# Moving the maxima steps of a batch one slot later in a software-pipelined cross attention

### Which function is being tuned?

```python
def _L0_xattn_ref(query, key, value, mask, Wq, bq, Wk, bk, Wv, bv, Wo, bo):
    B, S, D, H = (2, 256, 128, 16)
    DH = D // H
    q = _split_heads(query @ Wq.T + bq)
    k = _split_heads(key @ Wk.T + bk)
    v = _split_heads(value @ Wv.T + bv)
    scores = jnp.einsum('bhqd,bhkd->bhqk', q, k) / math.sqrt(DH)
    scores = jnp.where(mask[:, None, :, :], scores, jnp.float32(1e-09))
    attn = jax.nn.softmax(scores, axis=-1)
    x = jnp.einsum('bhqk,bhkd->bhqd', attn, v)
    x = x.transpose(0, 2, 1, 3).reshape(query.shape[0], -1, H * DH)
    return x @ Wo.T + bo

x = x + _L0_xattn_ref(_layernorm(x), ctx_1024, ctx_1024, mask, ...)
x = x + _L0_attn_ref(_layernorm(x), ...)
x = x + _L0_ffn_ref(_layernorm(x), ...)
```

### Which lines change?

The table says in which slot, counted from a batch's first tile, each of its 16 maxima steps is done. Before, step 0 stood at offset -18 and 16 steps filled 12 slots; after, they fill 11, from -17 on. No other table is changed; the split of the maxima stays at -6 and the m_rows product at -5.

```diff
-MAX_AT = {-18: (0,), -17: (1, 2), -16: (3,), -15: (4,), -14: (5,), -13: (6,), -12: (7, 8), -11: (9,), -10: (10,),
-          -9: (11,), -8: (12, 13), -7: (14, 15)}
+MAX_AT = {-17: (0, 1), -16: (2,), -15: (3,), -14: (4,), -13: (5,), -12: (6, 7), -11: (8,), -10: (9,), -9: (10, 11),
+          -8: (12, 13), -7: (14, 15)}
```

### What does the profiler show before the change?

One profiled execution on the slowest core, in us unless ns is written; L12 is line 12 of the kernel. 1 busy time (PEld: TensorE's weight loads), 2 busy tenths in 40 slices (PEclk: granted clock), 3 DMA queues, 4 the chain that ended last, 5 costly groups with the idle time before them and its releaser, 6 DMA issues. The chain is left out here.

```text
span 1215.8 us, 41433 instructions
## 1 busy us (share of the span) xinstructions
PE 1085.0 (89%) x18314; PEld 723.9 (60%) x18314; DVE 805.1 (66%) x1435; ACT 642.5 (53%) x774; POOL 526.9 (43%) x630
## 2 busy tenths in 40 slices
PE   4489899999999999999999999997575699999996
PEld 2245566666665566666665666665444567777775
DVE  7878677887887777888787878884369841111115
ACT  5226556666666666666666666656352133333331
POOL 8786444555465544564555455620375310000001
PEclk8669999999999999999999999998887889999999
DMA  6966765665667555665666566540100000000001
GB/s 250 290 193 194 228 188 197 194 199 170 196 179 216 167 188 181 190 192 192 182 186 195 192 180 198 158 125 3 38 1 0 1 1 18 18 18 17 17 18 35
DMA packets 62865, 164.24 MB, mean 135 GB/s; under 512 B 7904, under 2 KB 18784, under 8 KB 62560
## 3 DMA queue, kind: packets, MB, share of 16 engines
q1 hardware_dynamic: 62688, 161.64, 42.8%
HBM read 117.88 MB, written 43.54 MB: 133 GB/s over the span
## 5 line engine op out<-in xcount | busy, mean ns | idle before, releaser
L620 ACT ACTIVATE probs<-score 128x1024 f32<-128x1024 f32 (+1 forms) x416 | 426.0, 1024 | 257.1 <-PE score L822 254.3
L654 DVE TENSOR_REDUCE mx<-maxps 128x2 f32<-128x802 f32 (+1 forms) x512 | 486.1, 985 | 89.5 <-PE maxps L804 87.9
L839 PE MATMUL pvps<-probs,v 128*17 128x128 f32 x6656 | 228.2, 276 | 0.6 <-issue 0.6
L521 POOL CAST kparts<-kf 128x400 bf16<-128x400 f32 (+1 forms) x128 | 68.0, 531 | 319.5 <-ACT kf L584 314.9
L822 PEld LDWEIGHTS score<-qc,kst 64*128 64x128 bf16 x6656 | 123.3, 96 | 127.2 <-ACT probs L620 82.5
L822 PE MATMUL score<-qc,kst 64*128 64x64 bf16 x6656 | 173.0, 192 | 24.0 <-ACT probs L620 19.7
L804 PE MATMUL maxps<-kst,qc 64*64 64x401 bf16 (+1 forms) x2048 | 172.5, 359 | 20.2 <-DVE mx L654 12.8
L839 PEld LDWEIGHTS pvps<-probs,v 128*17 128x17 f32 x6656 | 163.6, 98 | 13.0 <-issue 1.0
L1462 DVE SCALAR_TENSOR_TENSOR acc<-ps_dn,swe,acc 128x128 f32<-128x128 f32 x128 | 36.0, 344 | 171.9 <-PE ps_dn L1500 154.3
L1396 ACT ACTIVATE hT<-ps_up 128x512 f32<-128x512 f32 x128 | 76.0, 598 | 139.2 <-PE ps_up L1511 139.0
L789 PE MATMUL misc<-wv,ctxT 128*128 128x128 f32 (+1 forms) x832 | 130.1, 297 | 2.5 <-DVE v L684 1.4
(11 more groups left out here) (171 smaller groups left out, 702.4 us busy)
## 6 DMA issues: line engine op xcount, KB each, us to landing
kst<-k_scr SPq DMA_DIRECT2D x192, 400.2 KB, 4.3
k_scr<-kparts SPq DMA_DIRECT2D x32, 1200.8 KB, 5.1
ctxT<-in_ctxT SPq DMA_DIRECT2D x32, 800.5 KB, 6.7
kst<-in_mask SPq DMA_DIRECT2D x1, 3202.0 KB, 13.3
q_scr<-qc SPq DMA_DIRECT2D x6, 384.0 KB, 7.0
qc<-q_scr SPq DMA_DIRECT2D x6, 384.0 KB, 7.3
wup<-in_w_up SPq DMA_DIRECT2D x8, 256.0 KB, 2.7
wdn<-in_w_dn SPq DMA_DIRECT2D x8, 256.0 KB, 3.0
```

The lines of the kernel that those rows point to most:

```text
L620: nc.scalar.activation(probs[tile % NPR][0:n, :], score[0:n, :, :].rearrange("k a c -> k (a c)"), ACT.Exp).then_inc(exp_done, 1)
L654: nc.vector.tensor_reduce(mx2[:, chunk, 2 * quad:2 * quad + 2], maxps[s % 2][:, :, 0:MCH[chunk][1]], AX.X, ALU.max).then_inc(max_red, 1)
L839: last = nc.tensor.matmul(pvps[32 * g:32 * g + VW, r * P:(r + 1) * P], v[p][0:n, t, pair, :], moving[:, pair, :, :], start=(t == 0 and r = ...
```

### How long did it take before?

| | value |
|---|---|
| time, median of 3 runs | 1212.89 us (1210.73 to 1216.28) |
| profiled execution, its own time | 1217.64 us |
| its span | 1215.8 us |
| PE busy | 1085.0 us (89%) |
| DVE busy | 805.1 us (66%) |
| ACT busy | 642.5 us (53%) |
| POOL busy | 526.9 us (43%) |

### What was predicted before the run?

The prediction took TensorE as nearly always busy from about 140 to 800 us. It set 12 us of later m_rows against 6 us of saved key waits, plus 6 us, and forecast 1218 us, range 1206 to 1228 us.

### What happened to the run time?

Change in run time: +6.2%.

The kernel became slower: 1289.56 us (median of 10 runs, 1285.26 to 1297.69) against 1213.88 us (10 runs), a ratio of 1.0623 with a 95% interval of 1.0592 to 1.0653. The profiled execution took 1292.3 us with a span of 1290.4 us, 74.6 us longer than the span before.

The account below looks back on a forecast made before the run.

Parts of the forecast that it names:

- the keys would no longer be waited for: At step 0, first reader of a batch's keys: starting one slot later removes most of 7.4 us of TensorE waiting, counted 6 us.
- a third pair of steps in the last three slots: Six maxima steps instead of five before the split of the maxima: the last reduction comes some 0.7 us later.
- m_rows would follow by the same amount: m_rows product behind the split chain, no slack: about 0.7 us later, 0.29 us back; net about 0.4 us a batch, 12 us.
- VectorE's time unchanged: Whole kernel: total VectorE time stays the same, so only waits can move.
- 12 us of lateness: At the m_rows product: net about 0.4 us later for each of some 31 batches.
- all matmul time would stay the same: TensorE over the whole kernel: total matmul time stays the same, so only waits can move.

### Why was the prediction wrong?

The forecast was 1218 us, within 1206 to 1228 us; measured were 1289.56 us. (The forecast's own sum, 1212.89 plus 6, gives 1219.) The main cause of the measured outcome is a collision of VectorE and GpSimd. Five small VectorE operations, a chain, split the maxima for the TensorE product that turns them into rows (m_rows). Moved only 0.4 us, the second of them fell behind the start of a GpSimd cast, and from there on three of the five were held until a GpSimd instruction ended. The chain went from 1.33 to 2.54 us, and TensorE's wait for it from 2.0 to 50.7 us in all. With GpSimd's instructions in that stretch cut to 8 columns of 400, which leaves out part of the key split, the kernel took 1222.57 us, against 1289.56 us with them at full width. The second part of the cost is TensorE's clock, which fell behind the new wait in most batches.

Point by point:

- **That the keys would no longer be waited for, worth 6 us: right as a wait, but it bought no time.** The wait of 7.4 us is gone after the change, and with the later start but without a third pair of maxima steps at the end it was 1.3 us. In the slowed kernel that had this pair and kept the early start it was 1.1 us too, so there it isn't the later start alone that removes it.
- **That a third pair of steps in the last three slots would push the last reduction back by 0.7 us: right in direction, with about 0.4 us in place of 0.7.** The chain behind it began 0.04 us ahead of the slot's scores before (520.31 and 520.35 us) and 0.35 us behind them after (505.08 and 504.73 us). With the pair moved to an early slot instead, and the later start kept, the kernel took 1221.39 us; with the pair alone and the early start kept, 1281.68 us (one run). So the third pair at the end triggers the loss, and the later start doesn't.
- **That m_rows would follow by the same amount, net 0.4 us in each batch and 12 us in all, with VectorE's time unchanged: here the prediction failed.** It carried over the chain's 1.33 us as a constant, and the growth of the chain to 2.54 us stood in the sum at nothing. VectorE was busy 34.4 us longer, and three operations of the chain make up 35.9 us of increase. The trace of before already held a warning: the chain's cast took 0.39 us there, though it has the same 8 elements as its neighbours of 0.17 us, and it ended at 521.43, just behind GpSimd's cast at 521.40. The last operation started 0.01 us ahead of GpSimd's next instruction. The prediction reads TensorE and VectorE and does not mention GpSimd. The missing term was worth some 67 us, the difference that the short GpSimd instructions made.
- **The rest of the sum comes out, in part by luck.** With GpSimd's work short, the ratio to before was 1.0052; the forecast's own ratio is 1218 to 1212.89, 1.0042. But that kernel's terms are others: TensorE's wait for the chain was 8.3 us in all against 2.0 before, where the forecast had 12 us of lateness, and the wait for ScalarE's copy of the rows, 10.2 us, was in no sum.
- **That all matmul time would stay the same: wrong by 21.9 us of TensorE busy time.** Behind the wait of 1.6 us in each batch the granted clock falls from 2.4 to 1.2 GHz for a while in most batches (a dip): 0.61 on average from 509.04 to 513.40 us, 0.95 from 200 to 800 us, where it was 1.00 before. With the wait filled by matmuls whose results are dropped, the clock was 1.00 again and the kernel took 1270.18 us, 19 us less with more work. The period of a batch was 24.04 us before, 25.94 us after without a dip and 27.64 us in one with it.
- **What it didn't count:** without the first maxima step in the slot of m_rows, nothing covers ScalarE's copy of the rows, and TensorE waits 10.1 us in all for it. This is more than what the keys give back; the kernel with the later start and no third pair at the end gained nothing (ratio 1.0040, 1.0013 to 1.0068).

The sum, by the two profiled executions: wait for the chain +48.7, TensorE busy +21.9, wait for the copied rows +9.9 (0.2 to 10.1), wait for the reductions of the maxima +5.5 (12.8 to 18.3), wait for the keys -7.4; 78.6 us, where the span grew by 74.6. The rest of -4.0 us lies in smaller waits of TensorE, the largest 2.4 us for the rows' DMA into the queries, which is gone after the change. That the 21.9 us come from the dips is shown by the filled wait: with it the three large groups of unchanged matmuls took 29.5 us less than after the change, and 1.1 to 3.1 us less each than before it. Why a few batches have no dip stays open.

The Trainium skill, page "SBUF — State Buffer", section "Who interferes with whom", says that VectorE shares one pair of memory ports with GpSimd, that casts and `tensor_scalar` may take it, that `tensor_tensor` with both inputs in SBUF contends with GpSimd's reads, and that whoever comes second "fully blocks" for the whole instruction. The trace agrees, by the three ends 0.03 us behind GpSimd's, and by the operation that started 0.02 us ahead of a GpSimd instruction (505.81 and 505.83 us) and kept its 0.17 us. The same section says a `tensor_reduce` never contends on this chip; that agrees too: before the change the chain's reduction started at 520.31 us, while a GpSimd instruction ran until 520.47, and took its usual 0.21 us. The page "TensorE: Matmul & The Clock Gate" of the Trainium skill, section "What's actually happening", tells of a gate that sets the clock by how busy TensorE has recently been; the trace agrees, by 0.61 behind the idle stretch and by 1.00 once it was filled.

### What carries over to other kernels?

Before a chain of small VectorE operations moves by some tenths of a microsecond, look at what GpSimd runs at its new place: an operation of 0.17 us can take 0.81 us there, and a chain with waits between its links can lose anew at each link. An operation that takes twice its neighbours' time at the same size can be a sign that the chain already touches such a place: the cast took 0.39 us beside neighbours of 0.17. And where TensorE sets the time, a new wait in each period can cost more than its length: here the wait was followed by a lower clock in most batches, at about 1.5 us more each.

### What did the runs show of the hardware?

Two things were not expected. A lead of 0.01 us was enough for VectorE: before the change the last operation of the chain started 0.01 us ahead of GpSimd's next instruction and took its 0.17 us (median 174 ns); after it, it started 0.11 us behind one (506.81 and 506.70 us) and took 0.81 us (median 806 ns). And more work made the kernel faster: eight fp32 matmuls without use, 2.05 us in each batch, took 19 us off the time, with the granted clock at 1.00 in place of 0.95.
